# Pair products on 8 cores: five of eleven input loads are queued between stores instead of ahead of them

**Profiler page.** The page is one execution under the profiler, slowest core; times in us unless marked ns, Lnnn a source line. Parts: engine busy times, 40 slices in busy tenths (PEclk is TensorE's granted clock), DMA queues, the critical chain, the costliest instruction groups (busy, mean ns, idle before and its releaser), DMA issues.

```text
span 283.0 us, 2820 instructions; the slowest of 8 cores (275.9 to 283.0 us)
## 1 busy us (share of the span) xinstructions
PE 217.1 (77%) x816; PEld 173.3 (61%) x816; DVE 168.1 (59%) x138; ACT 40.3 (14%) x81; POOL 76.6 (27%) x84
## 2 busy tenths in 40 slices
PE   0047960000499999999999999999999999999950
PEld 0014740000378887888887888888878888888830
DVE  0005700000577787787877777777767777898860
ACT  0044120000012121121121112111211122111000
POOL 0017860000025252252252226222622226232100
PEclk9999995555588888888888888888888888899996
DMA  6999999999999999999998788788877888799994
GB/s 164 324 320 324 354 289 359 331 354 365 374 345 349 347 352 340 351 357 350 352 349 343 324 344 344 298 353 330 351 305 315 340 345 330 321 390 343 352 352 178
DMA packets 11534, 94.16 MB, mean 333 GB/s; under 512 B 1280, under 2 KB 1280, under 8 KB 1408
## 3 DMA queue, kind: packets, MB, share of 16 engines
q1 hardware_dynamic: 11520, 93.98, 90.7%
HBM read 21.63 MB, written 72.35 MB: 332 GB/s over the span
## 4 chain that ended last, share of the span: by engine, by line
PE 67%; DMA 26%; DVE 1%; issue 1%; POOL 1%; DVEq 1%; ACT 1%; SPq 0%; ACTq 0%; POOLq 0%
PE products L209 64%; DMA out<-stage 20%; DMA w_sb<-w 6%; PE products L191 3%; DVE stage L227 1%; POOL left_lo L165 1%; DVEq L89 1%; ACT left_hi L141 0%; ACT w_hi L150 0%; SPq L119 0%; DVEq L225 0%; ACT L150 0%; DVEq L221 0%; SPq L128 0%; ACTq L145 0%
## 5 line engine op out<-in xcount | busy, mean ns | idle before, releaser
L227 DVE TENSOR_TENSOR stage<-products,x_sb 128x1024 f32<-128x1024 f32 x138 | 168.1, 1224 | 106.6 <-DMA out<-stage 43.6
L209 PE MATMUL products<-left_hi,w_lo 128*128 128x512 f32 x264 | 92.2, 433 | 37.2 <-DVE stage L227 34.9
L172 POOL TENSOR_TENSOR w_lo<-w_sb,w_hi 128x256 fp32r<-128x256 f32 x69 | 50.6, 736 | 179.9 <-ACT w_hi L150 179.9
L209 PE MATMUL products<-left_lo,w_hi 128*128 128x512 f32 x264 | 90.0, 425 | 0.0
L209 PE MATMUL products<-left_hi,w_hi 128*128 128x512 f32 x264 | 89.7, 424 | 0.0
L209 PEld LDWEIGHTS products<-left_hi,w_lo 128*128 128x128 f32 x264 | 55.8, 212 | 53.0 <-issue 42.1
L209 PEld LDWEIGHTS products<-left_lo,w_hi 128*128 128x128 f32 x264 | 56.1, 213 | 11.6
L209 PEld LDWEIGHTS products<-left_hi,w_hi 128*128 128x128 f32 x264 | 56.1, 212 | 11.6
L150 ACT ACTIVATE w_hi<-w_sb 128x256 fp32r<-128x256 f32 x69 | 28.6, 417 | 197.8 <-PE products L209 190.3
L191 PE MATMUL products<-x_sb,w_sb 128*128 128x512 f32 x24 | 14.2, 725 | 18.2 <-DMA w_sb<-w 18.2
L165 POOL TENSOR_TENSOR left_lo<-x_sb,left_hi 128x1024 fp32r<-128x1024 f32 x11 | 26.2, 2386 | 6.0 <-ACT left_hi L141 6.0
## 6 DMA issues: line engine op xcount, KB each, us to landing
out<-stage SPq DMA_DIRECT2D x69, 1024.0 KB, 7.3
x_sb<-x SPq DMA_DIRECT2D x6, 2048.0 KB, 34.1
w_sb<-w SPq DMA_DIRECT2D x4, 2048.0 KB, 42.9
w_sb<-w SPq DMA_DIRECT2D x1, 640.0 KB, 58.0
```

The lines of the kernel that those rows point to most:

```text
L172: nc.gpsimd.tensor_tensor(w_lo[:, k % SPLIT_RING, :], w_sb[:, at], w_hi[:, k % SPLIT_RING, :].bitcast(F32), AluOpType.subtract).then_inc(w ...
L209: done = nc.tensor.matmul(products[:, p % product_ring, cut], stationary, moving[:, s % LEFT_RING, cut], start=m == 0, stop=m == len(passe ...
L227: nc.vector.tensor_tensor(stage[:, g % STAGE_RING, at], products[:, p % product_ring, :], x_sb[:, j, :], AluOpType.mult).then_inc(multipli ...
```

**Timings so far.**

| | before |
|---|---|
| time, median of 3 | 284.11 us (284.01 to 284.58) |
| profiled execution | 284.58 us |
| span of its slowest core | 283.0 us (cores 275.9 to 283.0) |
| PE, DVE busy | 217.1 us (77%), 168.1 us (59%) |
| ACT, POOL busy | 40.3 us, 76.6 us |
| HBM read, written | 21.63 MB, 72.35 MB; 332 GB/s over the span |

**Reference program.**

```python
pairs = list(itertools.combinations(range(24), 2))
xi = x[:, pi, :]
xj = x[:, pj, :]
p = jnp.einsum('bpe,pef->bpf', xi, W) * xj      # (4096, 276, 128) f32
```

**Patch.** SyncE issues the first six loads at the start, as before. The other five come one at a time in the same queue, each right behind the issue of store 14, 20, 32, 38 or 44 (counted from 0). Their order, sizes, places and semaphores stay the same, as do all other engines.

```diff
+LATE = 60
+LATE_STORES = (14, 20, 32, 38, 44)
...
-                order.append(("x", b))
+                order.append((p, "x", b))
...
-            order.append(("w", k))
+            order.append((p, "w", k))
...
+    first_loads = [load for load in order if load[0] < LATE]
+    late_loads = {after: [load] for after, load in zip(LATE_STORES, order[len(first_loads):])}
...
-            for what, n in order:
+            def load(what, n):
...
+            for _, what, n in first_loads:
+                load(what, n)
             for g in range(n_stores):

                 sp.wait_ge(multiplied, (g + 1) * STORE)
                 sp.dma_start(out[g], stage[:, g % STAGE_RING, :]).then_inc(stored[g % STAGE_RING], 16)
+                for _, what, n in late_loads.get(g, ()):
+                    load(what, n)
```

More of the change, by code:

```diff
@@ L52, in load_order @@
                 seen.add(b)
-                order.append(("x", b))
+                order.append((p, "x", b))
         if k < len(loads) and p == loads[k][0]:
-            order.append(("w", k))
+            order.append((p, "w", k))
             k += 1
-    order += [("x", b) for b in range(fields // BLOCK) if b not in seen]
+    assert len(seen) == fields // BLOCK
     return order
@@ L73, in pair_products @@
     order = load_order(pairs, fields, loads)
+    first_loads = [load for load in order if load[0] < LATE]
+    late_loads = {after: [load] for after, load in zip(LATE_STORES, order[len(first_loads):])}
+    assert len(first_loads) + len(late_loads) == len(order)
     lefts, first_pair, end_pair = [], [], []
```

**After the run.** New time over old: 1.0132, so slower.

| | before | after |
|---|---|---|
| time, median | 284.35 us (284.01 to 284.91) | 288.25 us (287.84 to 288.53) |
| ratio to before | | 1.0132 (95%: 1.0106 to 1.0157) |
| profiled execution, span of its slowest core | 284.58, 283.0 us | 288.45, 286.9 us |
| spans of the cores, mean | 275.9 to 283.0, 280.9 us | 275.9 to 286.9, 282.4 us |
| DMA queue of the transfers, share of 16 engines | 90.7% | 96.2% |

A forecast was written before the change was run, and what follows sets the result against it. Two bounds in turn: a late first store idling TensorE, then busy TensorE leaving DMA bandwidth unused. Only the latter was counted as gain: 100 us at 331 GB/s become 351 GB/s, 5.7 us less, giving 278.5 us (274.5 to 283).

The forecast's parts named there:

- The restart 26 us earlier: At the start: 9.07 MB of loads leave the front, the first store lands near 47 us, TensorE restarts 26 us sooner.
- Not a gain of 26 us, since the same bytes have to move: Whole kernel: the bytes taken from the start still move among the stores, so only bandwidth left unused later is gained.
- No engine waits for a late load: Among the stores: each late load is queued 28 us or more ahead of use, needs 18 us, should not stall TensorE.
- The unused bandwidth late in the kernel is worth 5.7 us: Late in the kernel: about 100 us at some 331 GB/s become 351 GB/s, 5.7 us less.
- From the restart the DMA is full at 351 GB/s: From TensorE's restart to the last load at store 44: the store backlog keeps the DMA full, taken at 351 GB/s.
- The stated way to the other side: Stretch of about 110 us with late loads: mixed traffic at 316 GB/s costs 12 us, about 290 us; slower 0.08.
- The rivals: Follow-up theories, no chance given: 2 MB transfers hold up the store ring; TensorE, held up at low clock, can't catch up.

**Why the prediction was wrong.**

The forecast was 278.5 us (274.5 to 283) and 0.87 for faster; the kernel went from 284.35 to 288.25 us. The main cause: five loads queued among the stores lower what a full DMA moves. With TensorE's work cut to one pass of three, so that the DMA bounds both, the kernel with all loads first took 281.24 us and the one with five late loads 288.66 us. From 72 to 215 us the slowest core moved 350 GB/s in the first and 326 GB/s in the second, both at a DMA share of 1.00.

- **The restart 26 us earlier: right.** The first store, issued at 27.52 us, landed after 18.73 us at 46.25 us (47 was forecast), and TensorE went on at 47.89 us instead of 74.84 us, 27 us sooner.
- **Not a gain of 26 us, since the same bytes have to move: right.** Both kernels move 94.16 MB per core, and the DMA, not TensorE, bounds the changed one: with the TensorE work cut to about a third it took 288.66 us for 288.25 us. (The late loads are 9.04 MB, not 9.07; it changes nothing.)
- **No engine waits for a late load: right.** None does after the start. The five loads landed in 18.7, 17.5, 16.3, 14.6 and 10.1 us, where 18 us were forecast for the 2 MB ones.
- **The unused bandwidth late in the kernel is worth 5.7 us: right in kind, too large.** The kernel before with one pass, whose DMA is full all along, took 281.24 us against 284.22 us: 3.0 us. The 351 GB/s of a stretch with only stores were taken to hold to the end; the slowest core of that one-pass kernel had 350 GB/s from 72 to 215 us and 345 from there to 250 us. Some of the 5.7 us was a rough reading: from 150 to 250 us the kernel before moved 328 to 335 GB/s, 332 in the mean, which by the same sum gives 5.3 us. And the unused bandwidth hangs on the clock granted to TensorE: two cores of the kernel before, at 0.97 and 0.98 from 72 to 215 us, had a DMA share of 1.00 and 0.99 and nothing left to win, while the other six, at 0.80 or 0.81, had 0.91 or 0.92. The Trainium skill (HBM Reference, Specifications) gives about 358 GB/s as one core's share when both cores of a pair work; this trace agrees, with 351 GB/s in a full stretch of stores.
- **From the restart the DMA is full at 351 GB/s: the step that failed.** Full it was, at 351 GB/s it was not. The slowest core moved 302 GB/s (72 to 90 us), 326 (90 to 110 us) and 296 (170 to 190 us) at shares of 0.97 to 1.02. The price of the late loads, taken between the two one-pass kernels, is 7.4 us. With the 3.0 us gained it leaves 4.4 us slower, where 3.9 us were measured.
- **The stated way to the other side, mixed traffic at the rate of the early loads (316 GB/s), about 290 us: this is what came**, and its chance of 0.08 for slower was far too small. Its price was too high (12 us where the runs show 7.4 us) and its form was off. It isn't a lower rate for each loaded byte: with the late 9.04 MB in one burst behind store 14 the one-pass kernel took 283.01 us, only 1.8 us over loads first. It grows with the number of changes from stores to loads and back, though not in proportion: two changes cost 1.8 us and ten 7.4 us, and forty, with the five loads cut into 20 pieces in the kernel with all its passes, took 291.74 us, only 3.5 us more than ten. The one burst and the pair it is compared with ran on two chips, on which the kernel before took 284.52 and 284.22 us.

The rivals fell. A transfer of 2 MB in the ring of stores doesn't cost by itself: with the five late loads turned into stores of equal size at the same places, the kernel took 283.89 us, 4.4 us less, and from 72 to 90 us its slowest core moved 352 GB/s for 302. TensorE's pauses and its granted clock (0.76 from 90 to 130 us and from 170 to 190 us) don't count either, as the one-pass kernels have the same loss.

At least part of the loss sits outside the core's own queue. In the changed kernel core 6 fell from 350 to 223 GB/s at 172 us with only stores in its queue, and core 7, which had issued a 2 MB load at 169.67 us, fell from 342 to 252 GB/s in the same 4 us. Cores 2 and 3 did the same, while cores 4 and 5 kept 344 to 365 GB/s from 170 to 176 us and fell to 193 GB/s after their own loads of 176 us. So a load seems to cost both cores of a pair (2 and 3, 6 and 7), in something that they share; the times of two cores can be set side by side only as far as the cores started together. With the late loads issued by ScalarE on a second DMA queue the one-pass kernel took 286.17 us: 2.5 of the 7.4 us go with the one queue, 4.9 us stay without it.

What stays open: that the shared thing is the memory, where reads and writes meet, is the likeliest reading but was only argued. Nor was it settled how the loss falls on the cores. The mean span rose from 280.9 to 282.4 us, the longest from 283.0 to 286.9 us, while three odd cores took 275.9 to 278.1 us; and in the kernel with the loads turned round the mean fell to 277.9 us but the slowest core took 282.3 us. The time is that of the slowest: of its 3.9 us more, the mean accounts for 1.5 us and the wider split for 2.4 us.

**What to carry to other kernels.**

When the DMA is the limit, moving loads behind stores gives no bytes back, and only bandwidth that lay unused can be won; count that first (here 3.0 us of 284), then price the mixed stretch by its own rate and not by that of stores alone. Keep loads together, as they did best here: all first was best (281.24 us with one pass), one late burst cost 1.8 us, five single loads 7.4 us. A DMA share of 1.00 went with 350 and with 326 GB/s, so read the GB/s beside it; and where a dip has no cause on its own core, look at the neighbour's queue.

**What the runs showed of the hardware.**

- At a DMA share of 0.98 to 1.01 the rate of a core was 350 GB/s with the loads first, 339 with one late burst, 330 with the loads on a second queue, 326 with five single ones (one pass, slowest cores, 72 to 215 us). The Trainium skill (DMA: Bandwidth & Descriptors, Rules for kernel authors) says that spreading transfers over issuing engines doesn't add bandwidth. Between 286.17 us on two queues and 288.66 us on one this case shows a small gain, in mixed traffic; with all loads first on one queue it is 281.24 us, faster than both.
- The rate of a core that was only storing fell with a 2 MB load on its neighbour: core 6 from 350 to 223 GB/s, when core 7 had one in its queue and fell from 342 to 252 GB/s, both at a DMA share of 0.97 or more.
- Cutting the TensorE work to about a third hardly changed the time (3.0 us less with loads first, none with loads late), though TensorE was busy 77% of the span before and 100% of it from 90 to 265 us. An engine that never idles can be nearly tied with the DMA.
- Even and odd cores, with equal bytes and programs, ended up to 11 us apart (275.9 and 286.9 us, after), with granted clocks of 0.843 and 0.847. With one pass and loads first they were within 2.9 us (276.0 to 278.9 us). With the late loads turned into stores they were 8.8 us apart (273.5 and 282.3 us), so the split doesn't need late loads.
